# A transformer block with ternary feed-forward weights on eight cores: first-stage casts and transposes moved on chip, GpSimd's share of two jobs moved to other engines

### Which function is being tuned?

```python
x = x + layernorm(attn(layernorm(x), wqkv, wo))      # x: 4 x 4096 x 1024, 16 heads of 64
x = x + layernorm(ffn(layernorm(x), w_gate, w_up, w_down))   # inner width 4096

# attn: q, k, v = x @ wqkv; rope(q), rope(k); logits = q k^T / 8, causal; softmax; @ v; @ wo

def _weight_quant(w):                      # ternary: -s, 0, +s
    scale = 1.0 / jnp.clip(jnp.mean(jnp.abs(w)), 1e-05)
    return jnp.clip(jnp.round(w * scale), -1.0, 1.0) / scale

def _act_quant(x):                         # 8 bits for each token
    scale = 127.0 / jnp.clip(jnp.max(jnp.abs(x), axis=-1, keepdims=True), 1e-05)
    return jnp.clip(jnp.round(x * scale), -128.0, 127.0) / scale

ffn(x) = bitlinear(silu(bitlinear(x, w_gate)) * bitlinear(x, w_up), w_down)
```

### What does the change do?

- First stage: wq, wk, wv come in fp32, 12 loads of 1 MB by hardware queues, and VectorE casts them (before: DMA with cast, started by GpSimd). TensorE transposes the normalized tokens against an identity into PSUM and ScalarE copies them to `xT` (before: DMA transposes). The rotary products are two of 1024 columns (before: four of 512). The order of the projections of the first two chunks is new; v's PSUM holds half as much.
- |w| is summed in the first stage for two matrices (32 pieces); the down matrix is summed in attention by ScalarE, one piece of 1024 columns in 5 steps.
- Attention: VectorE splits the maxima itself. GpSimd makes 64 ternary pieces (gate, up), by comparison with two thresholds. For the 32 pieces of the down matrix ScalarE takes two Sign activations, of w·s − 0.5 and w·s + 0.5, and GpSimd adds them (values −2, 0, 2; the scale is halved).
- Masks are products of 64 rows for each head, so both heads fit the array side by side. `pT` has 4 buffers, and the products with v are issued for two steps at a time.

```diff
 def abs_upto(slot):
-    return NABS * slot // 32                    # NABS = 48
+    return NABS * max(0, slot - 4) // 28        # NABS = 32
+SUM_STEP = {3 + 5 * k: k for k in range(NSUM)}
+SUM_LOAD = {5 + 5 * k: k + 1 for k in range(NSUM)}
+SIGN_LOW = {182 + 12 * k: k for k in range(32)}
+SIGN_HIGH = {187 + 12 * k: k for k in range(32)}
+SIGN_LOAD = {189 + 12 * k: k + 1 for k in range(31)}
...
     def program_gpsimd(e):
-        for j in range(4):
-            e.dma_start(
-                bass.AP(wkS, j * 256, [[8192, 128], [1024, 8], [1, 256]]),
-                bass.AP(wk_h, j * 256, [[1024, 128], [131072, 8], [1, 256]])
-            ).then_inc(d_wk[j], 16)
...
         def ternary(m):
-            e.tensor_scalar(wpn[:, 0:1024], t, wscl[:, wi:wi + 1], 0.5,
-                            ALU.mult, ALU.is_gt)
-            e.tensor_scalar(wpn[:, 1024:2048], t, wscl[:, wi:wi + 1], -0.5,
-                            ALU.mult, ALU.is_lt)
-            e.drain()
-            e.tensor_tensor(w_q[wi][:, r * 1024:(r + 1) * 1024],
-                            wpn[:, 0:1024], wpn[:, 1024:2048],
-                            ALU.subtract, saturate=False)
-            e.drain().then_inc(g_w, 1)
-            if m + 3 < NW:
-                load_w(m + 3)
-        def split_maxima(n):
...
-            e.wait_ge(v_nm, n + 1)
-            if n >= 2:
-                e.wait_ge(d_fold[(n - 2) % NF], 16 * ((n - 2) // NF + 1))
-            e.tensor_copy(hi, src)
-            e.drain()
-            e.tensor_tensor(lo, src, hi, ALU.subtract)
-            e.drain().then_inc(g_mt, 1)
+            e.tensor_scalar(wpn[:, 0:1024], t, wthr[:, wi:wi + 1], None,
+                            ALU.is_gt)
+            e.tensor_scalar(wpn[:, 1024:2048], t, wthr[:, 2 + wi:3 + wi],
+                            None, ALU.is_lt)
+            e.drain()
+            if m + 2 < 64:
+                load_w(m + 2)
+            e.tensor_tensor(q, wpn[:, 0:1024], wpn[:, 1024:2048],
+                            ALU.subtract, saturate=False)
+            e.drain().then_inc(g_w, 1)
+        def add_signs(r):
+            q = wdS[:, r * 1024:(r + 1) * 1024]
+            e.wait_ge(s_lo, r + 1)
+            e.wait_ge(s_hi, r + 1)
+            e.tensor_tensor(q, q, sgn[:], ALU.add,
+                            saturate=False).then_inc(g_sg, 1)
...
         for x in range(NX):
-            for k in range(ev0, EVENT_UPTO[x]):
-                if k in ENDS_AT:
-                    split_maxima(ENDS_AT[k])
...
-            if x >= 2 and m < NW and (x - 2) * 110 >= m * 560:
+            if x - 8 in SIGN_HIGH:
+                add_signs(SIGN_HIGH[x - 8])
+            if m < 64 and x * 64 >= m * NX:
                 ternary(m)
                 m += 1
...
     def program_scalar(e):
+        def place_x(n):
+            c, r = n // 4, n % 4
+            e.wait_ge(t_tp, n + 1)
+            e.activation(
+                bass.AP(xT, (c % 2) * 4096 + r * 128,
+                        [[8192, 128], [512, 8], [1, 128]]),
+                tp[:, (n % 2) * 1024:(n % 2 + 1) * 1024].rearrange(
+                    "p (k t) -> p k t", k=8), AF.Copy).then_inc(s_xt, 1)
+        def sum_piece(r):
+            e.wait_ge(d_ws, 16 * (r + 1))
+            e.activation(wsg[:], wsg[:], AF.Abs,
+                         accum_out=wsum[:, NABS + r:NABS + r + 1])
+            e.drain().then_inc(s_sum, 1)
+        def sign_low(r):
+            e.wait_ge(d_ws, 16 * (NSUM + r + 1))
+            if r == 0:
+                e.wait_ge(v_thr, 2)
+            e.activation(wdS[:, r * 1024:(r + 1) * 1024], wsg[:], AF.Sign,
+                         bias=cc[:, 2:3], scale=wscl[:, 2:3],
+                         saturate=False
+                         ).then_inc(s_lo, 1)
+        def sign_high(r):
+            if r >= 1:
+                e.wait_ge(g_sg, r)
+            e.activation(sgn[:], wsg[:], AF.Sign, bias=cc[:, 3:4], scale=wscl[:, 2:3],
+                         saturate=False
+                         ).then_inc(s_hi, 1)
...
     def program_vector(e):
         def rope(c, k):
-            e.tensor_tensor(rt[:, t:t + 512], f, cs, ALU.mult)
-            e.tensor_tensor(rt[:, t + 512:t + 1024], s_, sn, ALU.mult)
-            e.tensor_tensor(rt[:, t + 1024:t + 1536], s_, cs, ALU.mult)
-            e.tensor_tensor(rt[:, t + 1536:t + 2048], f, sn, ALU.mult)
+            e.tensor_tensor(rt[:, t:t + 1024], kqp[:, b:b + 1024],
+                            tab[:, o:o + 1024], ALU.mult)
+            e.tensor_tensor(rt[:, t + 1024:t + 2048], kqp[:, b:b + 1024],
+                            tab[:, o + 512:o + 1536], ALU.mult)
+        def cast(m):
+            dst = (wkS, wvS, wqS)[m // 4]
+            e.wait_ge(d_wc[m % 4], 16 * (m // 4 + 1))
+            e.tensor_copy(dst[:, (m % 4) * 2048:(m % 4 + 1) * 2048],
+                          stage[m % 4]).then_inc(v_wc, 1)
...
             if k in ENDS_AT:
                 m = ENDS_AT[k]
-                if m >= 4:
-                    e.wait_ge(g_mt, m - 3)
+                if m >= NM:
+                    e.wait_ge(d_fold[(m - NM) % NF], 16 * ((m - NM) // NF + 1))
                 e.drain()
                 e.reduce_max(
-                    nm[:, (m % 4) * 4:(m % 4 + 1) * 4],
+                    slot,
...
+                e.drain()
+                e.tensor_tensor(halves[:, :, :, 0], slot, halves[:, :, :, 1],
+                                ALU.subtract).then_inc(v_nm, 1)
...
     def program_tensor(e):
+        def turn_x(n):
+            e.wait_ge(s_xn, n + 1)
+            if n >= 2:
+                e.wait_ge(s_xt, n - 1)
+            for kk in range(8):
+                a, b = (n % 2) * 1024 + kk * 128, (n % 2) * 1024 + kk * 128
+                i = e.transpose(tp[:, a:a + 128], xn[:, b:b + 128],
+                                steps[:, 1280:1408])
+            i.then_inc(t_tp, 1)
...
             scores(x)
-            if x >= 2:
+            if x >= 3 and x % 2 == 1:
+                weigh(x - 3)
                 weigh(x - 2)
```

More of the change, by code:

```diff
@@ L24 @@
 NCH = 8
-NABS = 48
-NW = 96
+NABS = 32
+NSUM = 32
 NF = 8
+NM = 4
+NPT = 4
 LEAD = 18.0
+SIGN_AT = 0.5 + 2.0 ** -24
 def is_own(c):
@@ L278, in build_nc @@
     d_cst = sem("d_cst")
-    d_wk = [sem("d_wk%d" % i) for i in range(4)]
-    d_wv = [sem("d_wv%d" % i) for i in range(2)]
-    d_wq = [sem("d_wq%d" % i) for i in range(2)]
+    d_wc = [sem("d_wc%d" % i) for i in range(4)]
     d_x = [sem("d_x%d" % i) for i in range(4)]
-    d_xT = [sem("d_xT%d" % i) for i in range(2)]
     d_ro = [sem("d_ro%d" % i) for i in range(4)]
@@ L294, in build_nc @@
     d_rb = sem("d_rb")
-    d_w = [sem("d_w%d" % i) for i in range(3)]
+    d_w = [sem("d_w%d" % i) for i in range(2)]
+    d_ws = sem("d_ws")
     d_wo = sem("d_wo")
@@ L353, in build_nc @@
     t_dn = sem("t_dn")
-    NKQ = kq_end(NCH - 1)
+    NKQ = 48
+    stage = [wab[:, 0:2048], wab[:, 2048:4096], kS[1][:].bitcast(F32),
+             vS[1][:].bitcast(F32)]
     def x_rows(ti):
@@ L369, in load_x, with load_wc @@
                         ).then_inc(d_x[n % 4], 16)
[L371 to L383, removed]
+        def load_wc(w_h, m, j):
+            e.dma_start(stage[m % 4], w_h.ap()[:, j * 2048:(j + 1) * 2048]
+                        ).then_inc(d_wc[m % 4], 16)
         def store_kq(c, j, isq):
@@ L414, in load_first, with store_v @@
                         ).then_inc(d_h0[g], 16)
[L416 to L420, removed]
-            for j in range(4):
[L422 to L425, removed]
+        def store_v(c):
+            e.wait_ge(s_v, 8 * (c + 1))
             e.dma_start(
@@ L431, in program_sync @@
             ).then_inc(d_vs[c % 2], 16)
-            if is_own(c):
-                for j in range(4):
+        for n in range(4):
+            load_x(n)
+        for j in range(4):
+            load_wc(wk_h, j, j)
+        for n in range(4, 8):
+            e.wait_ge(s_xn, n - 3)
+            load_x(n)
+        for j in range(4):
+            e.wait_ge(v_wc, j + 1)
+            load_wc(wv_h, 4 + j, j)
+        for j in range(4):
+            store_kq(0, j, False)
+        for j in range(4):
+            e.wait_ge(v_wc, 5 + j)
+            load_wc(wq_h, 8 + j, j)
+        for n in range(8, 12):
+            e.wait_ge(s_xn, n - 3)
+            load_x(n)
+        for j in range(4):
+            store_kq(1, j, False)
+        for j in range(4):
+            store_kq(0, j, True)
+        store_v(0)
+        for n in range(12, 18):
+            e.wait_ge(s_xn, n - 3)
+            load_x(n)
+        store_v(1)
+        load_first(0)
+        for c in range(2, NCH):
+            for j in range(4):
+                n = 4 * (c + 1) + j + 6
+                store_kq(c, j, False)
+                if n < 32:
+                    e.wait_ge(s_xn, n - 3)
+                    load_x(n)
+                if is_own(c):
                     store_kq(c, j, True)
-            else:
+            store_v(c)
+            if not is_own(c):
                 load_first(c // 2)
+        e.wait_ge(v_wc, 12)
```

(165 more changed lines are left out.)

307 lines of the change are left out of this document (170 added, 137 removed).

### What does the profiler show before the change?

How to read it: one execution, slowest core, us unless ns; L and a number is a source line. 1 busy time by engine, 2 the same in 40 slices (tenths; PEclk the granted TensorE clock), 3 DMA queues, 4 the chain that set the end, 5 groups by cost and what they waited for, 6 DMA issues and landing times.

```text
span 2726.0 us, 41837 instructions; the slowest of 8 cores (2686.4 to 2726.0 us)
## 1 busy us (share of the span) xinstructions
PE 2024.6 (74%) x14594; PEld 936.7 (34%) x14594; DVE 1375.3 (50%) x1942; ACT 921.3 (34%) x996; POOL 1239.7 (45%) x847
## 2 busy tenths in 40 slices
PE   0876678867467467657576576688699999999997
PEld 0332233323233233223233232344344444444443
DVE  1654455745345345435444454467356555564653
ACT  0343344434234234334344343355322212112121
POOL 1343334587877887877877878820000000000000
PEclk9988888878779788779778788898899999999998
DMA  9799988112212212212213122120122222222121
GB/s 156 234 223 227 236 250 261 60 41 82 65 49 76 65 48 76 65 43 81 64 44 97 49 71 76 42 54 17 53 51 51 66 51 51 55 62 55 51 43 39
DMA packets 224884, 237.14 MB, mean 87 GB/s; under 512 B 160926, under 2 KB 191518, under 8 KB 215838
## 3 DMA queue, kind: packets, MB, share of 16 engines
q1 hardware_dynamic: 194588, 125.41, 18.7%
q0 software_dynamic: 23184, 58.73, 8.4%
q10 hardware_dynamic: 6912, 50.33, 5.9%
HBM read 175.47 MB, written 33.78 MB: 77 GB/s over the span
## 4 chain that ended last, share of the span: by engine, by line
PE 28%; POOLq 24%; POOL 14%; issue 13%; DMA 8%; DVEq 5%; DVE 5%; ACT 1%; ACTq 1%; SPq 0%
POOLq L668 13%; POOL wpn L666 12%; PE lp L1341 9%; PE dp L1355 8%; POOLq L672 7%; PE kqp L1156 3%; DMA xT<-xn 3%; DMA wab<-wgt 2%; PE cp L1326 2%; DVEq L1032 1%; PE vp L1171 1%; POOLq L697 1%; PE mp L1213 1%; POOLq L685 1%; DMA wab<-wut 1%
## 5 line engine op out<-in xcount | busy, mean ns | idle before, releaser
L811 ACT ACTIVATE pT<-st 128x1024 bf16<-128x1024 f32 x512 | 521.1, 1025 | 717.0 <-PE st L1259 652.9
L1248 PE MATMUL st<-fold,ones 64*128 64x512 bf16 (+1 forms) x1152 | 273.2, 403 | 416.9 <-DMA fold<-mt 416.4
L952 DVE TENSOR_REDUCE pm<-mp 128x2 f32<-128x1024 f32 (+2 forms) x384 | 438.0, 1141 | 244.6 <-PE mp L1213 173.1
L957 DVE TENSOR_REDUCE pm<-mp 128x1 f32<-128x512 f32 (+1 forms) x384 | 262.2, 683 | 406.9 <-PE mp L1213 286.3
L664 POOL TENSOR_SCALAR wpn<-wst,wscl 128x1024 bf16<-128x1024 f32 x96 | 356.3, 3711 | 17.2 <-issue 15.3
L666 POOL TENSOR_SCALAR wpn<-wst,wscl 128x1024 bf16<-128x1024 f32 x96 | 355.0, 3698 | 0.0
L1213 PE MATMUL mp<-kS,qS 64*128 64x512 bf16 (+3 forms) x1280 | 307.4, 377 | 48.0 <-DVE pm L952 32.6
L726 POOL TENSOR_SCALAR rs<-mv 128x1 f32<-128x1 f32 x32 | 7.0, 218 | 656.5 <-DVE mv L1007 656.5
L1259 PE MATMUL st<-qS,kS 64*128 64x256 bf16 (+1 forms) x2304 | 272.6, 284 | 0.0
L1341 PE MATMUL lp<-wgS,xqT 128*128 128x512 fp8e4 x1024 | 244.6, 382 | 36.9 <-DVE hbuf L1073 30.2
L1156 PE MATMUL kqp<-xT,wkS 128*128 128x512 bf16 x512 | 131.0, 415 | 165.2 <-DMA xT<-xn 165.2
(11 more groups left out here) (123 smaller groups left out, 2401.1 us busy)
## 6 DMA issues: line engine op xcount, KB each, us to landing
xin<-x SPq DMA_DIRECT2D x32, 512.0 KB, 8.2
wab<-wgt ACTq DMA_DIRECT2D x16, 1024.0 KB, 9.2
wab<-wut ACTq DMA_DIRECT2D x16, 1024.0 KB, 9.5
wab<-wdt ACTq DMA_DIRECT2D x16, 1024.0 KB, 7.8
wst<-wgt POOLq DMA_DIRECT2D x32, 512.0 KB, 4.5
wst<-wut POOLq DMA_DIRECT2D x32, 512.0 KB, 4.4
wst<-wdt POOLq DMA_DIRECT2D x32, 512.0 KB, 4.3
kt<-ro SPq DMA_DIRECT2D x32, 256.0 KB, 8.1
```

Of the source, the lines that this page charges most:

```text
L811: e.activation(pT[:, pb:pb + 1024], st[:, pa:pa + 1024], AF.Exp, scale=0.125).then_inc(s_exp, 1)
L952: e.reduce_max(bass.AP(pm, po, [[64, 128], [8, 2]]), bass.AP(mp, 0, [[1536, 128], [512, 2], [1, wid]]), axis=AX).then_inc(v_mx, 1)
L957: e.reduce_max(pm[:, po:po + 1], mp[:, 1024:1024 + wid], axis=AX).then_inc(v_mx, 1)
L1248: e.matmul(st[:, pa + a * 512:pa + a * 512 + 2 * w], ones2[lo:hi, :], bass.AP(fold, lo * NF * 256 + f0, [[NF * 256, 64], [0, 2], [1, w]]), ...
```

### How long did it take before?

| what | value |
|---|---|
| time, median of 3 runs | 2742.15 us (2730.05 to 2757.96) |
| span of the profiled execution, slowest of 8 cores | 2726.0 us (cores 2686.4 to 2726.0) |
| mean granted TensorE clock, that core | 0.877 of full speed |
| busy: TensorE, VectorE, ScalarE, GpSimd | 74%, 50%, 34%, 45% of the span |
| bytes in the first 476 us, by the page's slices | 156 to 261 GB/s, DMA engines 78 to 100% busy |

### What was predicted before the run?

The prediction took attention to be bound by GpSimd, with TensorE next. Attention's 414 us less 30 and 50 left about 330 us; 2742 - 330 - 100 gave about 2310 us, range 2235 to 2410 us.

### What happened to the run time?

The kernel after takes 2142.19 us (median of 4 runs, 2141.51 to 2148.05) beside 2750.06 us for the kernel before (2730.05 to 2777.1 in 4 runs). In some executions the cores of one die show a lower granted clock and the time is some per cent longer; the ratio and the times of the experiments leave these out (here the one of 2777.1 us, which puts the median of the kernel before at 2742.15 us).

The account below looks back on a forecast made before the run.

Parts of the forecast that it names:

- The main cause: Attention: bound by GpSimd, whose list of ternary pieces and splits the change shortens, so TensorE should set the pace.
- the pace of a free attention: Attention: a full step falls from 3.0 to 2.06 us; 440 steps x 0.94 = 414 us is the ceiling.
- 30 us more off the gain: Attention: 30 us taken off the 414 us because the fast window has somewhat fewer maxima for each step.
- ScalarE's 96 activations, priced at 50 us: Attention: 96 new activations of about 1 us each, partly in TensorE's idle time, take 50 us off the gain.
- The rival: Attention step back at 3.1 us, first stage gains nothing: about 2790 us; slower by over 1% had 1% chance.
- The first stage, priced at 100 us: First stage: fewer DMA transposes and loads and an earlier first projection save 100 us.
- the next bound, near 300 us: First stage: TensorE's work, with 256 short transposes added, bounds it near 300 us.
- The picture of a bound by bandwidth: First stage: projections waited 165.2 us for DMA-transposed tokens, in a stretch with DMA 93% busy and clock 0.80.
- The third stage: Third stage: it stays as it was, 0 us.

### Why the prediction missed

**The main cause was named rightly.** Attention was as long as GpSimd's list of work, and the change shortened that list until TensorE sets the pace. Attention fell from 1429 to 952 us, 477 of the 580 us by which the two traces differ. Step by step: with the splits of the maxima moved to VectorE alone it took 1188 us; with 32 of the 96 ternary pieces left out as well 1019 us; the kernel after with TensorE's old forms took 982 us, and the kernel after 952 us. So the splits give 241 us, the third of the pieces 169 us, the cheaper comparisons and what else is new, less ScalarE's added work, 37 us, and TensorE's forms 29 us. These parts hold in this order only, since the later ones meet TensorE's bound: with the splits put back on GpSimd at the end the kernel lost only 61 us.

**The step that failed is the pace of a free attention.** The prediction took it from 70 us of the kernel before, 1780 to 1850 us, just behind GpSimd's last piece: 34 full steps at 2.06 us. It then took 30 us more off the gain, for maxima that would be denser elsewhere. The kernel after with TensorE's old forms, and with the added activations, made 319 full steps in the middle 600 us: 1.88 us. What made the stretch slow is its end. The same stretch of the kernel before, cut at 1834.5 us, and below it the whole last head pair (the exponentials of full steps: us, ScalarE busy in them and their count, clock, DMA share, GB/s):

```profile
1780.00:1834.50 54.50, 29.38 (x29) 1.00 0.36 66
1834.50:1850.00 15.50, 5.12 (x5) 0.85 0.10 40
1806.00:1928.00 122.00, 64.89 (x64) 0.94 0.19 38
```

The first 29 steps took 1.88 us each, the pace that was measured later; the last 5 took 3.1 us each. In those 15.5 us VectorE stood 4.5 us for the store of the previous head pair's context, and TensorE 5.7 us for the maximum that VectorE reduced behind that. This happens in the last head pair: there VectorE, and not GpSimd, normalizes the context of each unit, with a reciprocal of 1.75 us and a product between its maxima, and waits in order for the store. The pair as a whole was not slow: from 1806 to 1928 us its 64 full steps took 1.9 us each. So it was the sample that was too short, with one wait in it that belongs to the end of the stage.

The same wait, longer, stands in the kernel after: 1.79 us for a full step from 600 to 1200 us, but 151 / 74 = 2.04 us from 1200 us to the end. VectorE's instructions there:

```profile
1246.59 1.23 DVE L1090 TENSOR_REDUCE pm<-mp 128x2 f32<-128x1024 f32 x1
1264.10 1.75 DVE L1129 RECIPROCAL ev<-ev 128x256 f32<-128x256 f32 x1 [16.29 <-DMA ctx<-ctb]
1265.93 0.42 DVE L1131 TENSOR_TENSOR ctb<-ev 128x256 bf16<-128x256 f32 x1
1266.27 0.68 DVE L1095 TENSOR_REDUCE pm<-mp 128x1 f32<-128x512 f32 x1
```

For 16.3 us no maximum is reduced, and TensorE is busy for 2.2 us of the 17.

In numbers: the prediction's attention, without its 50 us for ScalarE, is 1429 - 414 + 30 = 1045 us. Measured with TensorE's old forms it is 982 us with ScalarE's added work, or about 943 us without (982 - 39, an estimate, since the 39 us were measured with the new forms). The pace was thus about 102 us too slow. The rest of the miss in attention is TensorE's forms, 29 us, which the prediction left out without a reason, 50 - 39 = 11 us for ScalarE, and 5 us of rounding (the terms gave 334 us, the forecast 330).

**ScalarE's 96 activations, priced at 50 us.** With a constant in place of the down matrix's ternary weights, and so without these activations and their loads, the kernel took 2109 us and attention was 39 us shorter: right in kind and close in size. Signs among the exponentials brought no second table: in attention of the kernel after the table is loaded once, in 1283 ns. The Trainium skill, in "ScalarE: Activation LUTs", section "What ACT_TABLE_LOAD costs", gives about 1283 ns for a load at every switch to another set; the trace agrees with the figure and shows no switch.

**The rival, in which ScalarE holds the exponentials for loads and signs until a full step costs 3.1 us again.** It did not happen: a step is at 1.79 us, and ScalarE is busy 677 of 954 us in attention.

**The first stage, priced at 100 us, came to 100 us, and that was in part luck.** The prediction named the wait for DMA-transposed tokens (165.2 us) and an earlier first projection, and priced neither. The first projection starts 54 us earlier (25.1 us, where it was 78.9 us), and from there to the first exponential the stage is 46 us shorter (374 us, where it was 420 us). Of the 165.2 us of waits 78.9 us are the one before the first projection, and the transposes did not cause most of that: in a kernel after with the tokens turned by DMA again the first projection starts at 35.2 us. What it waited for in the kernel before was GpSimd, which had started 8 casting loads of the weights and then stood for 40.5 us among the row statistics of the first tile; ScalarE's first normalization waited for these until 55.4 us:

```profile
13.62 0.23 POOL L605 TENSOR_SCALAR rs<-mv 128x1 f32<-128x1 f32 x1 [1.07 <-DVE mv L873]
54.33 0.57 POOL L608 TENSOR_TENSOR rs<-rs,cc 128x1 f32<-128x1 f32 x1 [40.47 <-issue]
```

In the kernel after with the tokens turned by DMA, whose weights come by hardware queues, the same two instructions follow at once:

```profile
9.57 0.23 POOL L641 TENSOR_SCALAR rs<-mv 128x1 f32<-128x1 f32 x1 [1.30 <-DVE mv L965]
9.95 0.57 POOL L644 TENSOR_TENSOR rs<-rs,cc 128x1 f32<-128x1 f32 x1
```

So about 44 of the 100 us (78.9 - 35.2) come with the transposes still on the DMA. How the rest divides between the transposes and the other changes is open. TensorE's work, which the prediction named as the next bound, near 300 us, is 320 of the 373 us from the first projection on. With the DMA transposes back the kernel took 2281 to 2298 us and the first stage of four cores was 112 to 164 us longer, but that run has a cost of its own: ScalarE waited 199 us for transposes to free its two buffers, 5.4 us in the kernel before. The picture of a bound by bandwidth (DMA 93% busy in the stretch shown) is not borne out either: that run waited more with the DMA at 63 to 79%, and the kernel after runs the projections at clock 1.00 with DMA 90% busy.

**The third stage** was left out of the sum, and it is 3 us shorter.

### What carries over to other kernels?

When one engine's list of work sets the length of a stage, the gain of shortening it runs up to the pace of the next engine, and that pace has to be read from a stretch that does the same work. A stretch behind the limiting engine's last instruction can hold work that only the end of the stage has; cut it finer and compare its instructions and waits with those of the middle before using its rate. Here 70 us gave 2.06 us for a step, and the whole last head pair, 122 us, 1.9 us. A second check stands on the same pages: the next engine's busy time in the stage. TensorE was busy 975 us of attention before, most of it at clock 0.81; in the kernel after with TensorE's old forms the same 9890 instructions took 913 us at clock 0.98, in an attention of 982 us. A forecast of 1100 us should have been held against that number.

Taking a dependency off a busy in-order engine is not enough if another queue still waits for that engine. Moving the splits alone left the fold transposes in SyncE's program behind a store that waited 40 us for GpSimd.

### What was not expected of the hardware?

Between the two halves of a split GpSimd stood for up to 4.2 us with nothing that the profile names, 46 times and 168 us in all up to 1773 us, while each half takes 0.21 us. In a timeline of the kernel before, where the split follows a load that GpSimd had just issued:

```profile
1737.87 0.61 POOL L657 DMA_DIRECT2D wst<-wdt  x1 [0.59 <-issue]
1738.49 0.21 POOL L684 CAST mt<-nm 128x4 bf16<-128x4 f32 x1
1742.31 0.21 POOL L686 TENSOR_TENSOR mt<-nm,mt 128x4 bf16<-128x4 f32 x1 [3.61 <-issue]
...
1773.70 0.20 POOL L684 CAST mt<-nm 128x4 bf16<-128x4 f32 x1 [0.29 <-issue]
1774.05 0.22 POOL L686 TENSOR_TENSOR mt<-nm,mt 128x4 bf16<-128x4 f32 x1
```

The last two lines are the next split, behind one of the last pieces, which issue no load: no gap. Of the 64 splits of the kernel before, 44 begin within 0.1 us of the end of such a load, and in each of them the gap is 3.4 to 4.2 us; in the 18 that begin 4.3 us or more behind a load it is 0.15 us, twice 0.3 to 0.5 us. The 40.5 us at the start, behind 8 such loads, are of the same form, and they are gone in the kernels whose weights come by hardware queues. In both places the program waits between the two instructions for GpSimd's own work to end. That the loads cause the gap is an inference from these places; no run took the load before a split away alone.

GpSimd's comparison of 128 x 1024 fp32 values to bf16 takes 2.85 us with one operation and 3.71 us with two, while VectorE casts 128 x 2048 fp32 values to bf16 in 1.23 us. The Trainium skill, in "GPSIMD Engine Reference", section "4.1 Engine selection", calls GpSimd roughly at line rate for one input; for these two operations, which are not the same, the time of an element differs by a factor of 4.6 (2.85 / 1.23 x 2), and the measurement decides.
